# A value tile of the first graph before layer 1's second projection, and one last tile combined by ScalarE and GpSimd

### What is the reference?

```python
# x: (16, 512, 256), adj: (16, 512, 512), nodemask: (16, 512)
h = relu(layernorm(x))
x = x + L0(h, adj)                 # attention weighted by adj
h = relu(layernorm(x))
q, k = split(h @ Wqk)              # layer 1
v = h @ Wv                         # the values
agg = adj @ (k * mask[:, None])
w = mask * sum(q * agg, -1) / sqrt(256)
x = x + softmax(w over the 512 nodes)[:, None] * v
```

### What was edited?

Two value tiles of the first graph (instead of one) are computed ahead of the second graph's projection; they share PSUM bank 4. The small softmax products of the second graph move behind: the transposed log weights go into value tile 3 of the first graph, the maxima behind tile 0 of the second, the sum behind tile 1. TensorE's wait on `sv_ready` goes. The second graph's tile 0 is scaled by ScalarE and added by GpSimd; VectorE keeps tiles 1 to 3. ScalarE does all four tiles of the first graph before the second graph's exponentials. The second graph's stores are now tiles 1 and 2 together, then tile 0, then tile 3.

```diff
--- before.py
+++ after.py
@@ -64,7 +64,7 @@
         BANK_S = (2, 3, 4, 5)
         BANK_PV = (0, 2, 3, 1)
         BANK_S2 = ((4, 5, 6, 7), (5, 6, 0, 2))
-        BANK_V2 = ((4, 1, 3, 2), (5, 6, 4, 0))
+        PLACE_V2 = (((4, 0), (4, D), (3, 0), (1, 0)), ((5, 0), (6, 0), (2, 0), (0, 0)))
         BANK_SMALL = 7
         m1_psum_rows = ps[:, BANK_M1, :].rearrange("p (k d) -> p k d", k=KD)
 
@@ -77,7 +77,8 @@
             return ps[:, BANK_S[t]]
 
         def v2_tile(n, t):
-            return ps[:, BANK_V2[n.number][t], 0:D]
+            bank, at = PLACE_V2[n.number][t]
+            return ps[:, bank, at:at + D]
 
 
         ident, ones, neg_half = sb("ident", [P, P]), sb("ones", [P, P]), sb("neg_half", [P, T])
@@ -208,9 +209,12 @@
             for tiles in slice(0, 2), slice(2, 3), slice(3, 4):
                 sp.wait_ge(y_by_pool, tiles.stop)
                 stores = store(first, tiles)
-            for tiles in slice(0, 2), slice(2, 3), slice(3, 4):
-                sp.wait_ge(y_by_dve, tiles.stop)
-                stores = store(second, tiles)
+            sp.wait_ge(y_by_dve, 2)
+            stores = store(second, slice(1, 3))
+            sp.wait_ge(y_by_pool, T + 1)
+            stores = store(second, slice(0, 1))
+            sp.wait_ge(y_by_dve, 3)
+            stores = store(second, slice(3, 4))
             sp.wait_ge(stored, stores * DMA)
 
 
@@ -237,7 +241,7 @@
                     nc.gpsimd.tensor_tensor(adj_t, adj_t, mask_all[n.number][:], ALU.mult).then_inc(adjm_ready, 1)
 
             def add_residual(n, t):
-                pool.wait_ge(sv_ready, t + 1)
+                pool.wait_ge(sv_ready, n.count(T, t + 1))
                 x1_t = x1[n.number][:, t]
                 nc.gpsimd.tensor_tensor(x1_t, sv[:, t], x1_t, ALU.add).then_inc(y_by_pool, 1)
 
@@ -268,6 +272,7 @@
             power(ve2, rstd2, var2, 2, rstd2_ready)
             for t in range(T):
                 add_residual(first, t)
+            add_residual(second, 0)
 
 
         @block.scalar
@@ -325,7 +330,7 @@
 
             def softmax_v(n, t):
                 act.wait_ge(soft_ready, n.count(1, 1))
-                act.wait_ge(v2_psum[n.number], t + 1)
+                act.wait_ge(v2_psum[n.number], 2 if n is first and t == 0 else t + 1)
                 nc.scalar.activation(sv[:, t], v2_tile(n, t), ACT.Copy, scale=soft[n.number][:, t:t + 1]
                                      ).then_inc(sv_ready, 1)
 
@@ -404,11 +409,12 @@
             s2T_high(second, 1)
             exp_w(first)
             softmax(first)
-            for t in range(T - 1):
+            for t in range(T):
                 softmax_v(first, t)
             exp_w(second)
-            softmax_v(first, T - 1)
             softmax(second)
+            act.wait_ge(y_by_pool, 1)
+            softmax_v(second, 0)
 
 
         @block.vector
@@ -693,7 +699,7 @@
             maximum(second)
             inverse_sum(second)
             dve.wait_ge(soft_ready, second.count(1, 1))
-            for t in range(T):
+            for t in range(1, T):
                 dve.wait_ge(v2_psum[second.number], t + 1)
                 x1_t = x1[second.number][:, t]
                 nc.vector.scalar_tensor_tensor(out=x1_t, in0=v2_tile(second, t), scalar=soft[second.number][:, t:t + 1],
@@ -963,19 +969,18 @@
             pe.wait_ge(w1_ready, 1)
             pe.wait_ge(w_ready, first.count(T, 1))
             values2(first, 0)
+            values2(first, 1)
             project_s2(second)
             scores2(second, (0, 1))
             scores2(second, (2,))
             scores2(second, (3,))
 
-            values2(first, 1)
-            values2_beside(first, 2, lambda: log_weights_transposed(second))
-            values2(first, 3)
+            values2(first, 2)
+            values2_beside(first, 3, lambda: log_weights_transposed(second))
+            values2(second, 0)
             maxima_to_all(second)
-            values2(second, 0)
+            values2(second, 1)
             sum_to_all(second)
-            values2(second, 1)
-            pe.wait_ge(sv_ready, 1)
             values2(second, 2)
             values2(second, 3)
```

### What did one profiled run look like?

One profiled execution on the slowest core, in us unless ns is written; L12 is line 12 of the kernel. 1 busy time (PEld: TensorE's weight loads), 2 busy tenths in 40 slices (PEclk: granted clock), 3 DMA queues, 4 the chain that ended last, 5 costly groups with the idle time before them and its releaser, 6 DMA issues.

```text
span 75.9 us, 1230 instructions; the slowest of 8 cores (75.2 to 75.9 us)
## 1 busy us (share of the span) xinstructions
PE 70.5 (93%) x431; PEld 62.7 (83%) x431; DVE 56.8 (75%) x172; ACT 32.9 (43%) x63; POOL 25.7 (34%) x28
## 2 busy tenths in 40 slices
PE   4991999999999999999999999999999999999950
PEld 4990896898887799999888889998888888899940
DVE  1086349999999908999977999498998978984460
ACT  0616247568998618003669884000055051405400
POOL 4016000057997000001499999300700000116400
PEclk9999999999999999999999999999999999999999
DMA  1874989888899996300000000000000000000563
GB/s 21 266 186 126 304 318 235 298 154 98 204 270 356 354 366 234 150 22 0 0 0 0 4 0 0 0 0 0 0 0 9 0 0 0 0 4 0 207 225 120
DMA packets 3174, 8.60 MB, mean 113 GB/s; under 512 B 352, under 2 KB 992, under 8 KB 2784
## 3 DMA queue, kind: packets, MB, share of 16 engines
q1 hardware_dynamic: 2880, 8.00, 35.5%
q10 hardware_dynamic: 288, 0.52, 2.2%
HBM read 7.48 MB, written 1.05 MB: 112 GB/s over the span
## 4 chain that ended last, share of the span: by engine, by line
PE 86%; DMA 8%; POOL 1%; DVE 1%; issue 1%; POOLq 0%
PE ps L709 81%; DMA wq_sb<-wq_cols 8%; PE ps L716 3%; PE ps L724 1%; DVE x L699 1%; POOL ident L247 0%; POOL ones L244 0%; POOL ident L245 0%; PE ps L864 0%; PE ps L868 0%; PE ps L860 0%; POOLq L247 0%; POOLq L1016 0%; PE ps L898 0%
## 5 line engine op out<-in xcount | busy, mean ns | idle before, releaser
L221 POOL TENSOR_TENSOR rstd<-ve,neg_half 128x4 f32<-128x4 f32 x3 | 3.5, 1177 | 26.0 <-DVE ve L430 26.0
L237 POOL TENSOR_TENSOR adj_in<-adj_in,mask_all 128x512 f32<-128x512 f32 x8 | 10.0, 1286 | 1.1 <-DVE xn L459 1.1
L709 PE MATMUL ps<-vl,Ph 128*128 128x256 f32 x32 | 7.9, 281 | 0.0
L709 PE MATMUL ps<-vh,Ph 128*128 128x258 f32 x32 | 7.9, 282 | 0.0
L242 POOL TENSOR_TENSOR x<-sv,x 128x256 f32<-128x256 f32 x4 | 3.0, 738 | 13.6 <-ACT sv L329 13.5
L709 PE MATMUL ps<-hTh,sTh 128*128 128x512 f32 x16 | 6.5, 406 | 0.0
L709 PE MATMUL ps<-hTl,sTh 128*128 128x512 f32 x16 | 6.3, 396 | 0.0
L498 DVE TENSOR_TENSOR ps<-ps,adjT_in 128x512 f32<-128x512 f32 x8 | 5.5, 696 | 0.9 <-ACT ps L303 0.9
L709 PEld LDWEIGHTS ps<-vh,Ph 128*128 128x128 f32 x32 | 6.1, 190 | 0.0
L709 PEld LDWEIGHTS ps<-vl,Ph 128*128 128x128 f32 x32 | 6.0, 188 | 0.0
L709 PE MATMUL ps<-hTh,sTl 128*128 128x512 f32 x16 | 6.0, 395 | 0.0
(11 more groups left out here) (155 smaller groups left out, 203.0 us busy)
## 6 DMA issues: line engine op xcount, KB each, us to landing
adj_in<-adj SPq DMA_DIRECT2D x2, 1024.0 KB, 17.6
adjT_in<-adjT SPq DMA_DIRECT2D x2, 512.0 KB, 8.5
adjT_in<-adjT SPq DMA_DIRECT2D x1, 1024.0 KB, 18.6
x_in<-x SPq DMA_DIRECT2D x1, 512.0 KB, 5.4
wqkT_sb<-wqkT SPq DMA_DIRECT2D x1, 512.0 KB, 6.2
mask_all<-nodemask SPq DMA_DIRECT2D x2, 256.0 KB, 15.8
out<-x SPq DMA_DIRECT2D x2, 256.0 KB, 2.4
out<-x SPq DMA_DIRECT2D x4, 128.0 KB, 2.0
```

The lines of the kernel that those rows point to most:

```text
L221: nc.gpsimd.tensor_tensor(rstd[:], ve[:], neg_half[:], ALU.pow).then_inc(rstd_sem, 1)
L237: nc.gpsimd.tensor_tensor(adj_t, adj_t, mask_all[n.number][:], ALU.mult).then_inc(adjm_ready, 1)
L709: mm = nc.tensor.matmul(out_ap, stationary, moving, start=begins and i == 0, stop=ends and i == len(pairs) - 1)
```

### How long did it take before?

| what | value |
|---|---|
| time, median of 3 runs | 77.82 us (77.73 to 77.95) |
| span of the profiled execution, slowest core | 75.9 us (cores 75.2 to 75.9) |
| TensorE (PE) busy | 70.5 us, 93% |
| VectorE (DVE) busy | 56.8 us, 75% |
| ScalarE (ACT) busy | 32.9 us, 43% |
| GpSimd (POOL) busy | 25.7 us, 34% |
| granted TensorE clock, both dies | 0.999 |
| one ScalarE scaling of a value tile (L329), after 66 us | 468 ns |
| one GpSimd residual of a value tile (L242) | 738 ns |
| output stores (L205) | 2 of 256 KB, 4 of 128 KB |

### What happened to the run time?

Run time stayed within half a per cent, up by 0.35%.

| | before | after |
|---|---|---|
| time, median (7 runs each) | 77.74 us (77.58 to 77.95) | 78.04 us (77.83 to 78.23) |
| ratio to before, 95% interval | | 1.0035 (1.0019 to 1.0051) |
| spans of the eight cores in the profiled execution | 75.2 to 75.9 us | 75.7 to 76.3 us |

The account below looks back on a forecast made before the run. TensorE was taken to bound the stretch until the last VectorE combine, then the stores: 0.42 us later start, TensorE ending 0.29 us earlier, last bytes near 75.15 against 74.95, expected plus 0.15 us; 77.95 us, range 77.6 to 78.3.

Parts of the forecast that it names:

- The hole: On TensorE ahead of the second graph's projection: six more value matmuls (0.71 us) fill it; projection starts about 59.40, not 58.87.
- The saving: One tile fewer follows the sum: TensorE ends 0.29 us earlier, about 72.85; VectorE ends at 73.38 against 73.65.
- The first store 0.42 us later, the last one hardly earlier: Second graph's stores: first starts 0.42 us later; last issued at 73.6 against 73.7; each issue takes 0.33 us.
- The stream by bytes: Second graph's stores: bytes move about 0.8 us after an issue; 512 KB need 1.47 us, ending near 75.15.
- The rate: Second graph's stores at the end: bytes move at some 356 GB/s.
- The size: Whole kernel: plus 0.15 us, as three stores pressed together give back what TensorE saved; 77.95 us predicted.
- two ends of bytes: End of the stores: last bytes move at about 74.95 before the change and end near 75.15 after it.
- The chances: Whole kernel: 0.17 faster, 0.53 within 0.3%, 0.30 slower.
- The way to the faster side: End of kernel: the store queue doesn't bind, the end follows VectorE's 0.27 us, giving 77.55 us; chance of faster 0.17.

### Why the prediction had the right sign, and where its sum fell short

Times "behind the origin" are counted from the start of the ScalarE activation that writes the second graph's `hTh`, the last thing that both kernels do alike. An issue is the time that SyncE's queue is busy with starting one store.

The main cause of the slower time: the second graph's stores, 512 KB, start 0.42 us later, because its softmax does, and are then pressed together, so the last bytes move 0.22 us later than before although the last combine ends 0.30 us earlier. The last issue could have started at 15.66 us behind the origin; it waited for the queue until 15.90, took 0.45 us instead of 0.33, and its bytes met DMA engines that were full (a share of 0.99 and 1.03 in the two half microseconds ahead of the end, where before it was 0.59 and 0.74). Three runs show it. With only the last of these stores left, everything computed as in the change, the kernel took 0.9954 of the time of before (0.9929 to 0.9979). With 128 KB of the 512 KB left out and the three issues at the same times, it took 1.0003 (0.9981 to 1.0026). And with TensorE's order as before and only tile 0 handed to ScalarE and GpSimd, which delays the first of these stores by 0.61 us and leaves VectorE's last combine where it was, it took 1.0038 (1.0016 to 1.0060), with the last bytes 0.41 us later.

- The hole. The prediction said that six more value matmuls fill a hole on TensorE ahead of the second graph's projection, that the projection starts 0.53 us later, and that all up to the second softmax is 0.42 us late. Measured behind the origin: 0.52 and 0.41. Right.
- The saving. TensorE was to end 0.29 us and VectorE 0.27 us earlier. They end 0.29 and 0.30 us earlier. Right; the small products behind their new tiles made no new wait.
- The first store 0.42 us later, the last one hardly earlier. Measured 15.05 instead of 14.63 and 15.90 instead of 15.94 us behind the origin. Right. The prediction took 0.33 us for every issue; in fact the last one took 0.45 us, with another ending just ahead of it. That was missed, and by itself it moves the end of the last issue from 0.04 us earlier than before to 0.08 later.
- The stream by bytes. The 512 KB were to move from 15.97 to 17.42 us behind the origin, without a pause. The end was measured at 17.42, but the hit is partly luck: the stream began at 15.86 and took 1.56 us instead of 1.47, two errors that cancel. The early begin has a plain reason: the first two combines were counted with 0.49 us each, the mean of a row that holds a wait for TensorE, while they start 0.40 us apart, so the first store was put at 15.17 and started at 15.05. And the bytes are not all that sets the end. By the delay of 0.93 us from the end of the last issue to the last bytes, taken from the run with the last store alone, the last bytes of the change would move at 17.28 with nothing ahead of them, 0.08 us later than before; the bytes ahead add 0.14 (an estimate).
- The rate. A full stream moved at 340 to 367 GB/s in half a microsecond here. The Trainium skill, "DMA: Bandwidth & Descriptors", section "Specifications", gives a limit of about 358 GB/s between HBM and one core. These stores agree with it to about 5%; the loads in the first half of the program reached 407 GB/s in one of the 40 slices of the profile, above it.
- The size. The text said plus 0.15 us (and its forecast of 77.95 us is 0.13 above the 77.82 that it began from), the measurement says plus 0.27 (0.15 to 0.40 by the interval). The step that fell short is the last one, from the last bytes to the end. The prediction's own two ends of bytes, 74.95 and 75.15, already differ by 0.20 and not 0.15, and it took the time behind the last byte as constant. That time grew from 1.04 to 1.13 us (from 0.94 to 1.00, counted from the end of the very last packet), so the spans are 0.31 us longer, 0.22 of it up to the last bytes. The last store landed 2.26 us after its issue began, where before it had been 1.92 (means over the cores). Why a store that ends a full stream takes longer to be confirmed was not isolated.
- The chances. The likeliest case was given as within 0.3% (0.53), slower as 0.30. The measured ratio lies just beyond that bound, and its interval reaches from 0.19% to 0.51%.
- The way to the faster side, 77.55 us if the stores did not bind, did not occur. The run with the last store alone shows what it hung on: there the ratio was 0.9954, which would be 77.38 us.

What the prediction did not see: handing tile 0 to ScalarE and GpSimd has its own harm, as it takes tile 0 out of the first store and puts tile 2 in. With TensorE's new order alone, VectorE combining all four tiles and the stores as before, the kernel took 1.0032 (1.0012 to 1.0052), the same as with the whole change. Three tiles instead of four on VectorE brought the last combine 0.18 us forward and the time nothing, as the last issue stood at 15.90 in both. What stays open: the shares of bytes and issues are an estimate, and no run sets them apart by the time alone. Storing 128 KB less gave the time back but moved the last bytes by only 0.10 to 0.15 us; with tiles 0 and 3 in one store, one issue less, the last bytes moved at 17.45 and the ratio was 1.0020 (0.9999 to 1.0040), which excludes neither.

### What carries over to other kernels?

At the end of a program, count when the first of the last stores can go, not only when the last one can: if the bytes still to be stored take longer than the computation behind the first of them, time saved on the computation is lost, and a reordering that delays the first finished tile costs part of its delay. Here a first store 0.42 us later made the span 0.31 us longer, and one 0.61 us later made it 0.50 us longer. 512 KB took 1.56 us against 0.57 us from the first store's issue to the last combine's end. Splitting the stores finer did not help where they then stood closer than about 0.5 us (four stores instead of three: 1.0066 against 1.0035), and work taken off the engine that makes the last tile was worth nothing here, as the last store waited for the queue and not for the tile (1.0032 and 1.0035).

### What did the runs show of the hardware that was not expected?

The issue of a store on SyncE took 0.33 to 0.35 us when it stood alone, or 0.60 us and more behind another in the kernel before, and 0.35 to 0.46 us when another had started 0.38 to 0.50 us earlier. The time between them is not all of it: in the run with tiles 0 and 3 in one store, that store was issued 0.67 us behind the one ahead and took 0.39 us. With four stores of 128 KB (the change, with tile 1 stored as soon as it was combined) they took 0.33, 0.42, 0.45 and 0.45 us. Three or four stores of 128 KB in a row came 0.39 to 0.50 us apart and moved at 262 to 268 GB/s with a DMA share of 0.79 to 0.81, where 256 KB followed by two stores of 128 KB kept a share of about 1.0 and 340 to 367 GB/s. Two stores of 256 KB, 0.67 us apart, had a half microsecond of 0.87 and 291 GB/s between them.

With the last store alone, the first bytes moved about 0.8 us after the start of the issue, which is about 0.5 us after its end. The Trainium skill, "DMA: Bandwidth & Descriptors", section "Specifications", gives about 0.6 us to the first byte on the path of SyncE and ScalarE; this case's traces lie on either side of it, by where the count begins.
